# Node base beside two graph layers: one piece per pair of edge chunks, or two halves

## The chip, the cores and the metric

The kernel runs on one core of a Trainium2 chip. The metric is the time on the device in microseconds (us), the median of the runs. Engines: PE (matmuls), DVE (vector), ACT (scalar), POOL (GpSimd, which here issues indirect DMAs), SP (issues plain DMAs).

## What is computed

A chain of four graph layers over 100000 nodes with 16 features and 50000 edges sorted by target. Each layer adds its result to `x` and takes `h = max(layernorm(x), 0)`. What matters here is the third layer's node part and the fourth layer.

```python
f = B + x * (1.0 - x / K) * (x / C - 1.0)            # layer 2, per node
...
out = x @ root_w + root_b                            # layer 3, per node: "root"
out = out.at[dst].add(msg)
...
h = jnp.maximum(_layernorm(x, axis=-1), 0.0)         # layer 4: three graph convolutions
msg = h[src] * norm[:, None]
out = jax.ops.segment_sum(msg, dst, num_segments=n)
```

## The kernel before

The program is a row of stages (`gnn`), each with its own blocks per engine, closed by `end_stage`, a barrier of all engines: setup, features, attention, message sum, edge layer, `gcn_first`, `gcn_next` with W = 16, `gcn_next` with W = 32, `node_gcn`. Work on edges goes in 28 chunks of 14 x 128 edges, two chunks per pass of a loop (k = 0, the even one, and k = 1, the odd one; 14 passes i). The three edge stages of layer 4 follow one scheme:

- POOL (`gather_rows`, L1254) issues 14 indirect DMAs per chunk. It waits first for the chunk's index tile (`idx_in`) and for the row buffer to be free (`used`); there are two buffers of each.
- DVE adds the rows, does the chunk's arithmetic, and scans the sums of edges with the same target (`runs.scan`, L113 and L116).
- ACT makes the index tile for the same buffer one pass ahead (`place_indices`, L1262), spreads the scan's mask (L122) and copies the scanned rows for the store (`runs.place`, L128), all in the order of its program.
- SP stores each chunk's rows (L134) after `place`.
- At the end, DVE makes the sums that cross lanes (`lanes.vector`, L214 to L227), and POOL adds them to the stored table (`add_lane_carries`, L142), when all stores have landed.

In `gcn_first`, DVE runs per chunk: x3 (L1211), a layernorm (`centre`, `scale_relu`), y (L1218), scan. ACT makes one square root per chunk (L1165) ahead of the index tile. In `gcn_next`, `aggregate` (DVE, L1369 and L1371) is followed by PE's transposes (L1342), ACT's copy of them (`turned`, L1320), the index tile, PE's matmuls (L1347, L1348), and `finish` (DVE, L1380, then the scan). DVE's order there is: `aggregate` of chunk 2i+1, `finish` of 2i, node base, `aggregate` of 2i+2, `finish` of 2i+1.

`NodeBase` is work on the nodes that the layers' edge work doesn't need: it runs beside `gcn_first` (first half of the nodes) and `gcn_next` with W = 16 (second half), one block of 28 x 128 nodes per pass, and leaves `nbase` and `ndinv` for the last stage. Its parts:

- `load` (SP, L1427): three tiles, behind the stores of the pass before, and not before the DVE has used the last ones.
- `vector` (DVE, L1460 to L1481): x1 and its layernorm, the polynomial of layer 2, x2 (L1475); then from `centre` of x2 on a second layernorm, to `h2` (L1481). It needs three square roots of ACT on the way.
- `scalar` (ACT, L1434, L1436): the three roots, each when DVE has its variance, then the copy of the turned h2.
- `tensor` (PE, L1443, L1448): transposes of h2, then the root matmuls.
- `finish` (DVE, L1488): nbase = x2 + the matmuls' result.

Before, `vector`, `scalar` and `tensor` all stand in the even half of a pass (k = 0), after the chunk's own work, and `finish` at the end of the odd half.

Of the kernel before, what the change touches and what calls it, by code (L numbers as in the profile page):

```python
# [16 lines left out]
ALU = mybir.AluOpType  # L17
ACT = mybir.ActivationFunctionType
# [6 lines left out]
D = 16  # L25
# [60 lines left out]
def is_first(i):  # L86

    return isinstance(i, int) and i == 0
# [63 lines left out]
def over(ap, w):  # L152

    return ap.rearrange("p (n o) -> p n o", o=1).to_broadcast([ap.shape[0], ap.shape[1], w])
# [968 lines left out]
def gcn_first(core, io, d, m, lanes, base, qf, dinv, y0, nbase, ndinv):  # L1123


    nc, sem = core.nc, core.sem
    ctx, sb, ps = stage(core)
    runs = Runs(core, sb, "gf_", D, m["run_mask"])
    node = NodeBase(core, io, d, sb, ps, "gf_", nbase, ndinv, 0)
    NC = NT // G  # L1130
    at_f, next_f, not_end = sb("gf_at_f", [P, ET], I32), sb("gf_next_f", [P, ET], I32), sb("gf_not_end", [P, ET])
    chunk_from, upto = sb("gf_chunk_from", [1, EC], I32), sb("gf_upto", [1, NC], I32)
    below, covered = sb("gf_below", [1, NC, EC]), sb("gf_covered", [1, NC])
    ends_loaded, ends_own, node_own = sem("gf_ends_loaded"), sem("gf_ends_own"), sem("gf_node_own")
    idx, rows = sb("gf_idx", [P, 2, G], I32), sb("gf_rows", [P, 2, G, D])
    x3, xc, sq, h = (sb(f"gf_{n}", [P, G, D]) for n in ("x3", "xc", "sq", "h"))
    s, var, root, rs = sb("gf_s", [P, G]), sb("gf_var", [P, 2, G]), sb("gf_root", [P, 2, G]), sb("gf_rs", [P, G])
    p_lane = ps("p_gf_lane", [P, 512])
    two = lambda name: [sem(f"{name}{k}") for k in range(2)]
    lanes_ready, lanes_turned = sem("gf_lanes_in"), sem("gf_lanes_turned")  # L1140
    carry_in, carried = sem("gf_carry_in"), sem("gf_carried")
    idx_in, got, used = sem("gf_idx_in"), two("gf_got"), sem("gf_used")
    var_in, root_in, own, end_own = sem("gf_var_in"), sem("gf_root_in"), sem("gf_own"), sem("gf_end_own")
    LOOP = EC // 2
    with ctx, nc.Block() as block:
        @block.sync
        def _(sp):
            node.begin(sp)
            for dst, src in ((at_f, "dst_f"), (next_f, "next_f"), (chunk_from, "dst_from"), (upto, "upto")):
                sp.dma_start(dst[:], io[src]).then_inc(ends_loaded, DMA)  # L1150
            store_runs(sp, d["t3a"], runs, node)

        @block.gpsimd
        def _(pool):
            gather_rows(core, pool, d["t2"], idx, rows, idx_in, used, got)
            add_lane_carries(core, pool, d["t3a"], lanes, D, runs.stored, carry_in, carried)

        @block.scalar
        def _(act):
            for k in range(2):  # L1160
                place_indices(nc, act, 0, k, qf, idx, idx_in, got)
            for i, last in passes(act, LOOP, last_apart=True):
                for k in range(2):
                    act.wait_ge(var_in, 2 * i + k + 1)
                    nc.scalar.activation(root[:, k], var[:, k], ACT.Sqrt).then_inc(root_in, 1)  # L1165
                    if not last:
                        place_indices(nc, act, i + 1, k, qf, idx, idx_in, got)
                    runs.spread_mask(act, 2 * i + k, k)
                    if k or not is_first(i):
                        runs.place(act, 2 * i + k - 1, i if k else i - 1, 1 - k)  # L1170
                    if k == 0:
                        node.scalar(act, i)
            runs.place(act, EC - 1, LOOP - 1, 1)

        @block.tensor
        def _(pe):
            for i, _ in passes(pe, LOOP):
                node.tensor(pe, i, m["ident"][:])
            lanes.tensor(pe, D, True, p_lane, lanes_ready, lanes_turned)

        @block.vector
        def _(v):
            tt = nc.vector.tensor_tensor
            runs.clear(v)
            node.clear()
            v.sem_inc(used, 2)
            st = Steps(v, own, STEPS_GF)
            node_st = Steps(v, node_own, STEPS_NB)

            def final_rows():  # L1190

                e = Steps(v, ends_own)
                v.wait_ge(ends_loaded, 4 * DMA)
                e.did(tt(not_end[:], at_f[:], next_f[:], ALU.is_equal))
                over_chunks = chunk_from[:].rearrange("p (o e) -> p o e", o=1).to_broadcast([1, NC, EC])
                e.did(tt(below[:], over_chunks, over(upto[:], EC), ALU.is_lt))
                e.wait()
                e.did(nc.vector.scalar_tensor_tensor(m["end_f"][:], not_end[:], float(FAR), at_f[:], ALU.mult, ALU.add))
                e.did(nc.vector.tensor_reduce(covered[:], below[:], AX.X, ALU.add))
                e.wait()  # L1200
                e.did(nc.vector.tensor_scalar(m["need"][:], covered[:], 1.0, None, ALU.max))
                e.wait()

            for i, _ in passes(v, LOOP):
                if is_first(i):
                    final_rows()
                st.start_pass(i)
                for k in range(2):
                    c, at = 2 * i + k, cols(i * (2 * G) + k * G, G)
                    v.wait_ge(got[k], (i + 1) * (G * DMA))  # L1210
                    tt(x3[:], base[:, at, :], rows[:, k], ALU.add).then_inc(used, 1)  # L1211
                    v.wait_ge(used, c + 3)
                    centre(nc, st, x3[:], xc[:], sq[:], s[:], var[:, k], var_in)
                    v.wait_ge(root_in, c + 1)
                    scale_relu(nc, st, root[:, k], rs[:], xc[:], h[:])
                    st.wait()
                    adds = run_adds(y0, c)
                    st.did(tt(adds[:, :, 1:G + 1].rearrange("p w t -> p t w"), h[:], over(dinv[:, at], D), ALU.mult))  # L1218
                    runs.free(v, c)
                    st.wait()  # L1220
                    runs.scan(v, adds, c, k)
                    if k == 0:
                        node.vector(v, node_st, i)
                    else:
                        node.finish(v, i)
                st.end_pass()
            v.wait_ge(runs.scanned, 2 * EC)
            lanes.vector(Steps(v, end_own), runs.sums, D, True, p_lane, lanes_ready, lanes_turned, carry_in)

# [41 lines left out]
def gcn_next(core, io, d, m, lanes, W, weights, bias, table, sums_d, y, y_out, qf, dinv, nbase=None, ndinv=None):  # L1271


    nc, sem = core.nc, core.sem
# [20 lines left out]
    LOOP = EC // 2  # L1295
    NG = len(groups)
    with ctx, nc.Block() as block:
# [14 lines left out]
        def _(act):  # L1312
            for k in range(2):
                place_indices(nc, act, 0, k, qf, idx, idx_in, got)
            for i, last in passes(act, LOOP, last_apart=True):
                for k in range(2):
# [10 lines left out]
                    if k or not is_first(i):  # L1327
                        runs.place(act, 2 * i + k - 1, i if k else i - 1, 1 - k)
                    if node and k == 0:
                        node.scalar(act, i)  # L1330
            runs.place(act, EC - 1, LOOP - 1, 1)

        @block.tensor
        def _(pe):
            pe.wait_ge(consts, 2 * DMA)
            pe.wait_ge(ones_in, 1)
            for i, _ in passes(pe, LOOP):
                for k in range(2):
# [9 lines left out]
                        mm = nc.tensor.matmul(p_out[q][:, 0:n * W2], turned[0:n * W, k, q, :], wt[0:n * W, 0:n * W2],  # L1348
                                              start=False, stop=True)
                    mm.then_inc(out_in, 1)  # L1350
                    if node and k == 0:
                        node.tensor(pe, i, m["ident"][:])
            lanes.tensor(pe, W2, True, p_lane, lanes_ready, lanes_turned)

# [1 line left out]
        def _(v):  # L1356
# [29 lines left out]
            for i, last in passes(v, LOOP, last_apart=True):  # L1386
                aggregate(i, 1, 2 * i + 1)
                finish(i, 0, 2 * i)
                if node:
                    node.vector(v, node_st, i)  # L1390
                if not last:
                    aggregate(i + 1, 0, 2 * i + 2)
                finish(i, 1, 2 * i + 1)
                if node:
                    node.finish(v, i)
            v.wait_ge(runs.scanned, 2 * EC)
            lanes.vector(Steps(v, end_own), runs.sums, W2, True, p_lane, lanes_ready, lanes_turned, carry_in)

# [1 line left out]
class NodeBase:  # L1400
# [25 lines left out]
            rows = src[0:NP, :].rearrange("(c p j) w -> p c j w", p=P, j=G)  # L1426
            sp.dma_start(dst[:].rearrange("p (c j) w -> p c j w", j=G), rows[:, at, :, :]).then_inc(self.rows_in, DMA)  # L1427

    def scalar(self, act, i):
        if is_first(i):  # L1430
            act.wait_ge(self.ones_in, 1)
        for r in range(3):
            act.wait_ge(self.var_in, 3 * i + r + 1)
            self.nc.scalar.activation(self.root[:, r], self.var[:, r], ACT.Sqrt).then_inc(self.root_in, 1)  # L1434
        act.wait_ge(self.turn_in, i + 1)
        self.nc.scalar.copy(self.turned[0:TG * D], self.p_turn[:]).then_inc(self.turned_in, 1)  # L1436

# [16 lines left out]
    def vector(self, v, st, i):  # L1454
# [18 lines left out]
        st.did(tt(self.t3[:], self.t1[:], self.t2[:], ALU.mult))  # L1473
        st.wait()
        tt(self.x2[:], self.x2[:], self.t3[:], ALU.add).then_inc(self.used, 1)  # L1475
        v.wait_ge(self.used, i + 1)
        centre(nc, st, self.x2[:], self.xc[:], self.sq[:], self.s[:], self.var[:, 2], self.var_in)
        v.wait_ge(self.root_in, 3 * i + 3)
        st.did(nc.vector.reciprocal(self.rs[:], self.root[:, 2]))
        st.wait()  # L1480
        stt(self.h2[:], self.xc[:], 0.0, over(self.rs[:], D), ALU.max, ALU.mult).then_inc(self.h_in, 1)  # L1481
        v.wait_ge(self.h_in, i + 1)
        st.end_pass()

# [483 lines left out]
```

## Time and profile before

| | us |
|---|---|
| median of 3 runs | 6228.9 |
| runs | 6217.71 to 6233.73 |
| profiled execution | 6227.99 |
| its span | 6226.2 |
| PE / DVE / ACT / POOL busy | 2870.9 / 3963.1 / 1389.0 / 4533.0 |

A row of a timeline gives the start, the duration, the engine, the line, the operation and its output and inputs; in brackets, how long the engine had been idle and what ended that. "issue" is time in which the engine waited for nothing that the profile shows. A row of waits gives the instruction that waited, what it waited for, the total, how many times, and the longest. Tiles `gf_...` belong to the first layer's stage, `g_...` to the other two; `..nb_..` to the node base.

### The profile page before, as it was taken

To read this page: it belongs to the slowest core of one execution; us is meant where nothing else is said; L and a number is where in the kernel's file an instruction comes from. 1 tells how busy PE (TensorE), PEld (TensorE's weight loads), DVE (VectorE), ACT (ScalarE), POOL (GpSimd) and SP (SyncE) were. 2 spreads that over 40 slices of the span, in tenths; PEclk is the share of its full clock that TensorE was granted. 3 is DMA by queue.
4 is the path that set the end of the run, shared out by engine and by line. 5 is a ranking of instruction groups with operands and counts; after the bars stand their busy time and mean duration, and the time that the engine had idled before them with its cause. 6 is when DMAs were issued, how large, how long until landed. Compare 5 with 4: busy or idle time off the path is not lost. (4 is left out here: it accounts for less than half of the span.)

```text
span 6226.2 us, 55884 instructions
## 1 busy us (share of the span) xinstructions
PE 2870.9 (46%) x11892; PEld 1764.9 (28%) x11892; DVE 3963.1 (64%) x7151; ACT 1389.0 (22%) x3014; POOL 4533.0 (73%) x4040
## 2 busy tenths in 40 slices
PE   0766667667661110101017781001233345539998
PEld 0444444444441010101015550000111122224444
DVE  7988888888887555555537774554444333238886
ACT  1443343343341000000000000100111111115555
POOL 0777777777776888888867766776767577778883
PEclk9999999999999999999999999999999999999999
DMA  5222222222222222222210102222222122245552
GB/s 220 64 53 52 49 53 52 49 53 52 49 53 55 36 28 35 28 35 28 35 8 16 17 16 27 36 31 26 35 36 36 25 36 36 38 125 153 160 150 84
DMA packets 443730, 337.73 MB, mean 54 GB/s; under 512 B 291024, under 2 KB 397761, under 8 KB 443039
## 3 DMA queue, kind: packets, MB, share of 16 engines
q0 software_dynamic: 178432, 81.58, 13.0%
q1 hardware_dynamic: 211192, 232.33, 11.7%
q10 hardware_dynamic: 54054, 23.29, 1.3%
q14 instruction: 38, 0.30, 0.0%
q8 instruction: 14, 0.23, 0.0%
HBM read 190.56 MB, written 152.56 MB: 55 GB/s over the span
## 5 line engine op out<-in xcount | busy, mean ns | idle before, releaser
L613 PE MATMUL p_w<-att_ef,att_w 17*128 17x512 f32 x784 | 704.2, 1075 | 382.9 <-DMA att_ef<-in_ef_t 249.0
L827 POOL DMA_INDIRECT l_nodes<-ms_total,ms_to x392 | 615.3, 1570 | 133.2 <-issue 121.5
L560 POOL DMA_INDIRECT att_xsr<-x_and_h,att_xsi x392 | 429.2, 1095 | 266.0 <-DMA att_xsi<-in_src_s 147.1
L578 POOL DMA_INDIRECT att_nodes<-att_rows,att_end x392 | 491.6, 1254 | 127.1 <-issue 125.4
L858 PE MATMUL p_ms<-one_only,ms_same_before 128*128 128x49 bf16 x392 | 85.5, 218 | 1073.7 <-DVE ms_same_before L947 1073.7
L569 POOL DMA_INDIRECT att_xdr<-in_x,att_xdi x392 | 477.3, 1218 | 119.5 <-issue 119.2
L1254 POOL DMA_INDIRECT g_rows<-t3a_rows,g_idx x392 | 398.4, 1016 | 175.9 <-issue 121.2
L1612 POOL DMA_INDIRECT final_nodes<-fs_rows,end_f x392 | 419.3, 1070 | 119.5 <-issue 119.5
L812 POOL DMA_INDIRECT ms_a<-att_nodes,ms_idx x392 | 401.9, 1025 | 138.1 <-issue 104.6
L1254 POOL DMA_INDIRECT g_rows<-t3b_rows,g_idx x392 | 402.4, 1027 | 135.9 <-issue 125.5
L1254 POOL DMA_INDIRECT gf_rows<-t_rows,gf_idx x392 | 390.2, 995 | 133.8 <-issue 124.9
L1023 POOL DMA_INDIRECT el_rows<-l_nodes,el_idx x392 | 377.7, 964 | 139.1 <-issue 123.5
L1369 DVE TENSOR_TENSOR g_a<-g_rows,y 128x224 f32<-128x224 f32 (+1 forms) x56 | 40.7, 726 | 645.1 <-DMA g_rows<-t3b_rows,g_idx 380.1
L613 PEld LDWEIGHTS p_w<-att_ef,att_w 17*128 17x128 f32 x784 | 243.2, 325 | 702.1 <-DVE att_mxv L725 354.2
L1060 PE MATMUL p_el_w<-el_edge_w,el_ea 9*128 9x256 f32 x784 | 354.5, 640 | 110.6 <-DVE el_prod L1102 110.6
L858 PEld LDWEIGHTS p_ms<-one_only,ms_same_before 128*128 128x128 bf16 x392 | 46.3, 118 | 1081.1 <-DVE ms_same_before L947 1081.1
L622 PEld LDWEIGHTS p_att_out<-att_sel,att_ratio 128*128 128x128 f32 x1568 | 346.4, 333 | 15.5 <-issue 11.7
L622 PE MATMUL p_att_out<-att_sel,att_ratio 128*128 128x16 f32 x1568 | 336.8, 365 | 15.3 <-DVE att_ratio L706 15.3
L646 ACT COPY att_hs<-att_xsr 128x256 f32<-128x256 f32 x392 | 129.3, 400 | 853.1 <-DMA att_xsr<-x_and_h,att_xsi 851.6
L604 PE MATMUL p_hb<-ident,att_hs 128*128 128x128 f32 x784 | 192.9, 427 | 260.8 <-ACT att_hs L646 260.7
L1060 PEld LDWEIGHTS p_el_w<-el_edge_w,el_ea 9*128 9x128 f32 x784 | 251.1, 328 | 203.5 <-DVE el_prod L1102 130.1
L725 DVE TENSOR_TENSOR att_mxv<-p_w,att_hb 128x1024 f32<-128x1024 f32 x196 | 236.9, 1220 | 55.0 <-DVE att_num L748 37.4
(335 smaller groups left out, 7842.9 us busy)
## 6 DMA issues: line engine op xcount, KB each, us to landing
final_nodes<-att_zeros SPq DMA_DIRECT2D x98, 512.0 KB, 2.7
ng_f<-final_nodes SPq DMA_DIRECT2D x56, 896.0 KB, 6.4
ms_srow<-in_src_rows SPq DMA_DIRECT2D x28, 896.0 KB
x_and_h<-ft_row ACTq DMA_DIRECT2D x14, 896.0 KB, 3.6
att_pen<-pen_row SPq DMA_DIRECT2D x98, 128.0 KB, 3.2
t3c_rows<-g_row SPq DMA_DIRECT2D x28, 448.0 KB
fs_rows<-t3c_rows POOLq DMA_DIRECT2D x28, 448.0 KB, 5.6
ft_x<-in_x SPq DMA_DIRECT2D x14, 448.0 KB
```

Source lines behind the costliest of these rows:

```text
L560: nc.gpsimd.indirect_dma_start(out=xs_rows[:, k, t, :], out_offset=None, in_=d["xh"][:, :], in_offset=bass.IndirectOffsetOnAxis(ap=xs_idx[ ...
L569: nc.gpsimd.indirect_dma_start(out=xd_rows[:, k, t, :], out_offset=None, in_=io["x"][:, :], in_offset=bass.IndirectOffsetOnAxis(ap=xd_idx[ ...
L578: nc.gpsimd.indirect_dma_start(out=d["a0"][:, :], out_offset=bass.IndirectOffsetOnAxis(ap=end_idx[:, k, t:t + 1], axis=0), in_=rows[:, k, ...
L613: mm = nc.tensor.matmul(p_w[u][:, q, :], weights[:, (2 * q + u) * P:(2 * q + u + 1) * P], ef[:, k, :], start=True, stop=True)
L622: mm = nc.tensor.matmul(p_out[:, t, :], ratio[:, u, t * P:(t + 1) * P], sel[:], start=(u == 0), stop=(u == 1))
L725: tt(mxv[:, u, 1:3], p_w[u][:], hb[:, u:u + 1].to_broadcast([P, 2, W]), ALU.mult).then_inc(x_done, 1)
L812: nc.gpsimd.indirect_dma_start(out=a0r[:, k, t, :], out_offset=None, in_=d["a0"][:, :], in_offset=bass.IndirectOffsetOnAxis(ap=idx[:, k, t ...
L827: nc.gpsimd.indirect_dma_start(out=d["a1"][:, :], out_offset=bass.IndirectOffsetOnAxis(ap=to_idx[:, g, t:t + 1], axis=0), in_=total[:, g, ...
L1023: nc.gpsimd.indirect_dma_start(out=rows[:, k, t, :], out_offset=None, in_=d["a1"][:, :], in_offset=bass.IndirectOffsetOnAxis(ap=idx[:, k, ...
L1060: mm = nc.tensor.matmul(p_w[(k * NW + q) % 3][:, j * D * D:(j + 1) * D * D], ea[:, k, 2 * q + j, :], edge_w[:], start=True, stop=True)
L1254: nc.gpsimd.indirect_dma_start(out=rows[:, k, t, :], out_offset=None, in_=table[:, :], in_offset=bass.IndirectOffsetOnAxis(ap=idx[:, k, t: ...
L1612: nc.gpsimd.indirect_dma_start(out=d["f"][:, :], out_offset=bass.IndirectOffsetOnAxis(ap=m["end_f"][:, e * G + t:e * G + t + 1], axis=0), ...
```

## The change

The node base of a pass is cut behind x2. The first part (`vector`, two roots) stays in the even half of the pass; the rest, from `centre` of x2 to `h2`, becomes `second` and stands after the odd chunk's scan. ACT's third root and the copy of the turned h2 (`scalar_turned`) move to the odd half, and so does `node.tensor` on PE in `gcn_next`. In `gcn_first` PE has only the node base, so nothing changes there. `finish` moves from the end of a pass to the even half of the next pass, ahead of `vector`, and runs once more after the loop. Instructions, tiles, semaphores and loads are the same.

```diff
--- before.py
+++ after.py
@@ -1169,7 +1169,10 @@
                     if k or not is_first(i):
                         runs.place(act, 2 * i + k - 1, i if k else i - 1, 1 - k)
                     if k == 0:
-                        node.scalar(act, i)
+                        node.scalar(act, i, 0, 2)
+                    else:
+                        node.scalar(act, i, 2, 3)
+                        node.scalar_turned(act, i)
             runs.place(act, EC - 1, LOOP - 1, 1)
 
         @block.tensor
@@ -1220,10 +1223,13 @@
                     st.wait()
                     runs.scan(v, adds, c, k)
                     if k == 0:
+                        if not is_first(i):
+                            node.finish(v, i - 1)
                         node.vector(v, node_st, i)
                     else:
-                        node.finish(v, i)
+                        node.second(v, node_st, i)
                 st.end_pass()
+            node.finish(v, LOOP - 1)
             v.wait_ge(runs.scanned, 2 * EC)
             lanes.vector(Steps(v, end_own), runs.sums, D, True, p_lane, lanes_ready, lanes_turned, carry_in)
 
@@ -1327,7 +1333,10 @@
                     if k or not is_first(i):
                         runs.place(act, 2 * i + k - 1, i if k else i - 1, 1 - k)
                     if node and k == 0:
-                        node.scalar(act, i)
+                        node.scalar(act, i, 0, 2)
+                    elif node:
+                        node.scalar(act, i, 2, 3)
+                        node.scalar_turned(act, i)
             runs.place(act, EC - 1, LOOP - 1, 1)
 
         @block.tensor
@@ -1348,7 +1357,7 @@
                         mm = nc.tensor.matmul(p_out[q][:, 0:n * W2], turned[0:n * W, k, q, :], wt[0:n * W, 0:n * W2],
                                               start=False, stop=True)
                     mm.then_inc(out_in, 1)
-                    if node and k == 0:
+                    if node and k == 1:
                         node.tensor(pe, i, m["ident"][:])
             lanes.tensor(pe, W2, True, p_lane, lanes_ready, lanes_turned)
 
@@ -1387,12 +1396,16 @@
                 aggregate(i, 1, 2 * i + 1)
                 finish(i, 0, 2 * i)
                 if node:
+                    if not is_first(i):
+                        node.finish(v, i - 1)
                     node.vector(v, node_st, i)
                 if not last:
                     aggregate(i + 1, 0, 2 * i + 2)
                 finish(i, 1, 2 * i + 1)
                 if node:
-                    node.finish(v, i)
+                    node.second(v, node_st, i)
+            if node:
+                node.finish(v, LOOP - 1)
             v.wait_ge(runs.scanned, 2 * EC)
             lanes.vector(Steps(v, end_own), runs.sums, W2, True, p_lane, lanes_ready, lanes_turned, carry_in)
 
@@ -1426,12 +1439,14 @@
             rows = src[0:NP, :].rearrange("(c p j) w -> p c j w", p=P, j=G)
             sp.dma_start(dst[:].rearrange("p (c j) w -> p c j w", j=G), rows[:, at, :, :]).then_inc(self.rows_in, DMA)
 
-    def scalar(self, act, i):
+    def scalar(self, act, i, first, last):
+        for r in range(first, last):
+            act.wait_ge(self.var_in, 3 * i + r + 1)
+            self.nc.scalar.activation(self.root[:, r], self.var[:, r], ACT.Sqrt).then_inc(self.root_in, 1)
+
+    def scalar_turned(self, act, i):
         if is_first(i):
             act.wait_ge(self.ones_in, 1)
-        for r in range(3):
-            act.wait_ge(self.var_in, 3 * i + r + 1)
-            self.nc.scalar.activation(self.root[:, r], self.var[:, r], ACT.Sqrt).then_inc(self.root_in, 1)
         act.wait_ge(self.turn_in, i + 1)
         self.nc.scalar.copy(self.turned[0:TG * D], self.p_turn[:]).then_inc(self.turned_in, 1)
 
@@ -1473,12 +1488,16 @@
         st.did(tt(self.t3[:], self.t1[:], self.t2[:], ALU.mult))
         st.wait()
         tt(self.x2[:], self.x2[:], self.t3[:], ALU.add).then_inc(self.used, 1)
+
+    def second(self, v, st, i):
+
+        nc = self.nc
         v.wait_ge(self.used, i + 1)
         centre(nc, st, self.x2[:], self.xc[:], self.sq[:], self.s[:], self.var[:, 2], self.var_in)
         v.wait_ge(self.root_in, 3 * i + 3)
         st.did(nc.vector.reciprocal(self.rs[:], self.root[:, 2]))
         st.wait()
-        stt(self.h2[:], self.xc[:], 0.0, over(self.rs[:], D), ALU.max, ALU.mult).then_inc(self.h_in, 1)
+        nc.vector.scalar_tensor_tensor(self.h2[:], self.xc[:], 0.0, over(self.rs[:], D), ALU.max, ALU.mult).then_inc(self.h_in, 1)
         v.wait_ge(self.h_in, i + 1)
         st.end_pass()
```

## Rows read from the trace of the kernel before

**Rows 1.** The gathers' line in three stages: stretch, length, POOL busy (instructions), clock, DMA.

```profile
3759.40:4273.40 514.00, 389.07 (x392) 1.00 0.24 32
...
4298.60:4862.60 564.00, 397.47 (x391) 1.00 0.24 34
...
4907.60:5434.60 527.00, 401.49 (x391) 1.00 0.28 35
```

**Rows 2.** Waits in the second layer's stage: who for whom, total, times, longest.

```profile
POOL g_rows L1254 <- issue: 121.5, 379, 2.4
...
POOL g_rows L1254 <- ACT g_idx L1262: 45.3, 13, 4.8
```

**Rows 3.** Waits in the first layer's stage.

```profile
POOL gf_rows L1254 <- issue: 124.9, 391, 2.3
```

**Rows 4.** Timeline of POOL, second layer: start, us, instruction, [idle before].

```profile
4576.70 0.95 POOL L1254 DMA_INDIRECT g_rows<-t3a_rows,g_idx  x1 [0.30 <-issue]
...
4579.21 0.94 POOL L1254 DMA_INDIRECT g_rows<-t3a_rows,g_idx  x1 [0.30 <-issue]
...
4600.53 0.95 POOL L1254 DMA_INDIRECT g_rows<-t3a_rows,g_idx  x1 [4.83 <-ACT g_idx L1262]
```

**Rows 5.** Timeline of DVE, the same pair of chunks.

```profile
4579.76 0.54 DVE L1369 TENSOR_TENSOR g_a<-g_rows,y 128x224 f32<-128x224 f32 x1 [13.62 <-DMA g_rows<-t3a_rows,g_idx]
...
4580.83 0.91 DVE L1380 SCALAR_TENSOR_TENSOR y<-g_p_out,dinv 128x224 f32 x2
...
4583.18 0.60 DVE L1460 TENSOR_TENSOR g_nb_x<-g_nb_x,g_nb_a 128x448 f32<-128x448 f32 x1
...
4590.80 0.62 DVE L161 TENSOR_REDUCE g_nb_s<-g_nb_x 128x28 f32<-128x448 f32 x1
...
4594.26 0.62 DVE L1481 SCALAR_TENSOR_TENSOR g_nb_h<-g_nb_xc,g_nb_rs 128x448 f32<-128x448 f32 x1
```

**Rows 6.** Timeline of ACT, the same pair.

```profile
4586.65 0.23 ACT L1434 ACTIVATE g_nb_root<-g_nb_var 128x28 f32<-128x28 f32 x1 [2.37 <-DVE g_nb_var L174]
...
4596.08 0.59 ACT L1436 COPY g_nb_turned<-g_nb_p_turn 112x512 f32<-112x512 f32 x1 [2.21 <-PE g_nb_p_turn L1443]
...
4599.49 0.20 ACT L1262 CAST g_idx<-qf 128x14 int32 x1
```

**Rows 7.** Timeline of DVE, end of the second layer.

```profile
4865.35 0.54 DVE L1369 TENSOR_TENSOR g_a<-g_rows,y 128x224 f32<-128x224 f32 x1 [13.28 <-DMA g_rows<-t3a_rows,g_idx]
...
4889.29 0.91 DVE L1380 SCALAR_TENSOR_TENSOR y<-g_p_out,dinv 128x224 f32<-128x224 f32 x2 [9.17 <-PE g_p_out L1348]
...
4891.53 0.60 DVE L1488 TENSOR_TENSOR node_base<-g_nb_x,g_nb_p_lin 128x448 f32<-128x448 f32 x1
...
4893.84 0.25 DVE L227 TENSOR_SCALAR lane_carry<-g_p_lane,head 128x32 f32<-128x32 f32 x1 [0.40 <-PE g_p_lane L206]
```

**Rows 8.** Timeline of DVE, last pair of the first layer.

```profile
4267.48 0.63 DVE L1460 TENSOR_TENSOR gf_nb_x<-gf_nb_x,gf_nb_a 128x448 f32<-128x448 f32 x1 [4.44 <-DMA gf_nb_a<-l_nodes]
...
4279.32 0.39 DVE L1211 TENSOR_TENSOR gf_x<-base,gf_rows 128x224 f32<-128x224 f32 x1 [0.16 <-DVE gf_nb_h L1481]
```

**Rows 9.** Timeline of ACT, last pair of the first layer.

```profile
4260.81 0.56 ACT L128 COPY gf_row<-gf_sums 128x224 f32<-128x224 f32 x1
...
4284.33 0.57 ACT L128 COPY gf_row<-gf_sums 128x224 f32<-128x224 f32 x1 [1.72 <-DVE gf_sums L116]
```

**Rows 10.** Timeline of ACT, end of the second layer.

```profile
4884.47 0.37 ACT L1320 COPY g_turned<-g_p_turn 112x256 f32<-112x256 f32 x1 [2.57 <-PE g_p_turn L1342]
...
4891.65 0.96 ACT L128 COPY g_row<-g_sums 128x448 f32<-128x448 f32 x1 [5.47 <-DVE g_sums L116]
```

**Rows 11.** Timeline of POOL, end of the second layer.

```profile
4895.59 1.61 POOL L142 DMA_INDIRECT t3b_rows<-lane_carry,head_row  x1 [32.02 <-DMA t3b_rows<-g_row]
```

**Rows 12.** Timeline of POOL, end of the first layer.

```profile
4273.35 1.19 POOL L1254 DMA_INDIRECT gf_rows<-t_rows,gf_idx  x1 [0.30 <-issue]
...
4287.66 1.60 POOL L142 DMA_INDIRECT t3a_rows<-lane_carry,head_row  x1 [13.12 <-DMA t3a_rows<-gf_row]
```

## The prediction

> **What bounds the kernel now.** The program is a row of stages with a barrier between them, so a stage is judged alone and what it saves reaches the end. I first read the busy time in the three stretches in which POOL issues the edge gathers at L1254 (28 chunks of 14 indirect DMAs each), then the waits in the two stages that the change touches, then the timelines of one pair of chunks, then the two stage ends.
>
> The stretches last 514.0 us in the first graph layer, 564.0 in the second and 527.0 in the third [rows 1]. They issue the same number of gathers, and the third carries no node base, so the second is the odd one. Its waits say why: besides 121.5 us of the usual gap between issues, POOL waits 45.3 us, in 13 pieces, for `g_idx`, the index copy that ACT makes [rows 2]. Busy 397.5, gaps 121.5 and this 45.3 make 564.3: the stretch is fully told. The first layer has only the gap, 124.9 us over 391 issues [rows 3]: POOL runs there without a stop, and nothing on DVE, ACT or PE can shorten that stretch.
>
> The timeline shows the mechanism. The last gather of a chunk is issued at 4576.70, its rows are used at 4579.76, 3.06 us later; the next wait on the index is 4.83 us, before 4600.53 [rows 4, 5]. DVE runs the node base in one piece from 4583.18 until `nb_h2` ends at 4594.88 [rows 5]. ACT sits in order in `node.scalar`: square root at 4586.65, a third root, the copy of the turned tile at 4596.08, and only after that, and after PE's transposes queued behind the node matmuls, the index copy at 4599.49 [rows 6]. So the odd chunk's index waits for the whole node base and its trip through PE and ACT.
>
> **What the change does to a pair of the second layer.** No instruction is added or removed; the order changes. I count from the moment at which a chunk's rows are first used (DVE L1369). POOL begins the next chunk 1.81 us before that (4576.70 + 1.25 against 4579.76 [rows 4, 5]) and needs 14 x 1.25 = 17.5 us for it, so it asks for the index after that at +15.7.
>
> Odd chunk: aggregate until `finish` begins, 1.07; `finish` until the node work, 2.35 [rows 5]; then the moved `node.finish` of the pair before, 0.60 [rows 7], whose matmuls ran half a pair ago; the first half starts at +4.0. Its second root starts 3.47 after that (4583.18 to 4586.65 [rows 5, 6]) and takes 0.23, so ACT is free at +7.7, and PE has turned the chunk long before, since the node matmuls are no longer ahead of it. The index stands at about +8.2 and POOL could start 1.04 later (4599.49 to 4600.53), at +9.3: 6.4 us of slack where there was a wait.
>
> Even chunk: here the second half now sits, so this is the place where the stall could go. Aggregate and `finish` 3.42; second half from 4590.80 to 4594.88, 4.08, so `nb_h2` ends at +7.5 [rows 5]; from there to the index copy 4.61 (4594.88 to 4599.49, with PE's node matmuls and the chunk's transposes in it [rows 5, 6]), so +12.1; POOL could start at +13.2. It asks at +15.7. **The cover is 2.5 us**; each us beyond it costs 13 us, one per pair.
>
> SP: the loads of the next node tiles are queued behind the store of the odd chunk, which waits for `place`, which ACT now runs after the index copy at about +12.9. From `place` to the first use of the loads the first layer needs 6.67 us, where DVE does wait for them (4260.81 to 4267.48 [rows 8, 9]); here they land by +19.6, and the first half wants them at 17.5 + 4.0 = +21.5. Another 2 us of cover; beyond it the delay falls on the odd chunk's side, which has 6.4.
>
> So all 13 waits go: 45.3 less the ordinary gap of 0.30 each, **-41.4 us**. What is late next is POOL itself: the stretch becomes 564.0 - 41.4 = 522.6, between its two neighbours.
>
> **The first layer's pairs** stay at POOL's pace. DVE has 5.0 us per chunk (4279.32 to 4284.33 [rows 8, 9]), 7.6 + 4.1 of node base, 0.6 of `node.finish` and 4.4 of waiting for loads in 36.7 us (514.0 / 14). The even chunk's index follows its own root some 3 us after landing, and ACT has left `scalar_turned` of the pair before by 5.0 + 4.08 + 1.20 + 0.59 = 10.9 us after the odd landing, 6.6 before the next one. Price 0; if that cover went, 14 us for each us.
>
> **The two stage ends** do change, since the last second half now stands between the last chunk and the lane sums. Second layer: landing at 4865.35, POOL's closing add at 4895.59, 30.24 later, because `finish` of the last chunk came only at 4889.29 [rows 7, 10, 11]. Afterwards: ACT free at +7.7, `finish` 4.82 after its copy (4884.47 to 4889.29), +12.5, when DVE has just left the first half (4.0 + 7.62 = 11.6); +2.24 to its end; +4.08 of second half, 18.8; at most 4.61 until the node matmuls are done, 23.4; `node.finish` to the lane carry 2.31 + 0.25, +26.0. The store path (18.8 + 1.20 + 0.59 until `place`, then 3.94 as now) ends at 24.6, earlier. **-4.2 us.** First layer: the last chunk lands at 4273.35 + 3.06 = 4276.4, plus 0.2 because that issue took 1.19; DVE, now free then, is done with it at 4281.6, not 4284.3; second half 4285.7, node matmuls 4290.3, carry 4292.9, against the add at 4287.66 [rows 12]. **+5.2 us.** Together +1.0.
>
> Unknown: how long the issues themselves take when they no longer pause. The busy sum at L1254 is 389.1, 397.5 and 401.5 us in three stages with other vector work beside them [rows 1]. I keep 397.5, as the vector work stays the same; the ends are -8 and, taking the same distance upward, +9.
>
> Sum: -41.4 + 1.0 = -40.4. The profiled execution took 6227.99 us (span 6226.2), the median of the runs is 6228.9, so they agree: 6227.99 - 40.4 = 6187.6. I take **6187 us**.
>
> **Rivals.**
> 1. *Part of the stall returns at the even chunk* (0.06). The cover there is the smallest of all, 2.5 us, and the sum is made of times when DVE and PE were differently filled. A path 1 to 2 us longer than the cover costs 13 to 26 us: 6200 to 6213. For it: a fetch gap of over 2 us occurs in a gather loop (longest issue gap 2.4 [rows 2]). Against: such a gap appears in few pairs, and on POOL itself it adds cover.
> 2. *The stall only changes its chunk* (0.05): the even index comes 2.5 + 3.2 us late in each pair (41.4 / 13 = 3.2), all that was saved goes again, and the time is 6229. That is also the case in which the change doesn't do what it says. Against it: every piece of the path is read from a row.
> 3. *Slower* (0.03), the same mechanism further on: ACT, in order, holds the even index behind root, turned copy and PE's matmuls. From 5.7 us beyond the sum above (POOL able to start at +18.9 only) it costs more than it saves. If PE came to the even chunk two trips of a copy and its matmuls (4.82 each [rows 7, 10]) later than counted, it would be 9.6 - 2.5 = 7.1 us in each pair: 6187 + 13 x 7.1 = 6279. Against: PE has nothing else queued there; the odd chunk's matmuls ended half a pair before.
> 4. *POOL's issues get longer beside vector work that used to fall into its pauses* (0.03). That is the aggregate at L1369, 0.54 us per pair, 7 us in all if POOL stood still for it: 6194. Against: the gather issued at 4579.21, beside the aggregate at 4579.76, took 0.94 us, no more than others [rows 4, 5]. The Trainium skill, SBUF — State Buffer, section Who interferes with whom, says that VectorE and GpSimd share a port pair which one of them holds for a whole instruction, and that a vector instruction with two SBUF inputs contends with a GpSimd instruction that reads SBUF. By that rule the issue would have been held up; the trace disagrees for this instruction.
>
> **How the numbers follow.** The forecast has 0.83. Its own spread is the issues' -8 and +9, some 3 us for the stage ends and the runs' own -11 to +5 around the median; the low end is 6173, the high one 6206, which takes in rival 4 and half of rival 1. About 0.3% (19 us) is what a measurement of this kernel can tell from no change: faster by more means under 6210. Forecast, rival 4 and nearly all of rival 1 give 0.91; within 0.3%: 0.06; slower: 0.03.
>
> **What would show it.** Right: no wait of POOL for `g_idx` in the second layer, its stretch 515 to 532 us, the first layer's still near 514 with the gap alone; POOL's pause before the closing add 28 us in place of 32 in the second layer [rows 11] and 18 in place of 13 in the first [rows 12]; ACT's index copies at +8 and +12. Wrong: any `g_idx` row among POOL's waits, above all at even chunks; a busy sum at L1254 over 406; a new wait of POOL in the first layer.

## The result, and the profile after

The changed kernel takes 6177.1 us (median of 6 runs, 6169.3 to 6182.6) where the kernel before, measured with it, takes 6227.9: a ratio of 0.992, 95% interval 0.9908 to 0.9933. The profiled execution took 6169.3 us, its span is 6167.5.

The line of the gathers (L1260 now) in the three stages, the stretch in which it runs, its length and POOL's busy time in it:

```profile
3747.00:4261.80 514.80, 390.04 (x392) 1.00 0.24 32
4292.10:4809.70 517.60, 389.16 (x391) 1.00 0.25 36
4851.50:5377.70 526.20, 400.79 (x392) 1.00 0.28 35
```

Against [rows 1] the second layer lost 46.4 us; the first and the third stand where they stood. POOL's waits:

```profile
POOL t3b_rows L142 <- DVE lane_carry L227: 28.7, 1, 28.7
...
POOL t3a_rows L142 <- DVE lane_carry L227: 18.1, 1, 18.1
...
POOL g_rows L1260 <- ACT g_idx L1268: 3.7, 12, 0.3
```

The row of 45.3 us [rows 2] has become twelve waits of 0.3, the ordinary gap between two issues. The pause before the closing add grew from 13.1 to 18.1 us in the first layer and shrank from 32.0 to 28.7 in the second; in both it is now DVE's lane carry, not a store, that ends it.

One pair of the second layer and its end, DVE, then ACT, then POOL:

```profile
4516.02 0.54 DVE L1378 TENSOR_TENSOR g_a<-g_rows,y 128x224 f32<-128x224 f32 x1 [11.90 <-DMA g_rows<-t3a_rows,g_idx]
...
4533.04 0.53 DVE L1378 TENSOR_TENSOR g_a<-g_rows,y 128x224 f32<-128x224 f32 x1 [5.35 <-DMA g_rows<-t3a_rows,g_idx]
...
4539.81 0.62 DVE L1500 SCALAR_TENSOR_TENSOR g_nb_h<-g_nb_xc,g_nb_rs 128x448 f32<-128x448 f32 x1
...
4813.48 0.53 DVE L1378 TENSOR_TENSOR g_a<-g_rows,y 128x224 f32<-128x224 f32 x1 [11.46 <-DMA g_rows<-t3a_rows,g_idx]
...
4825.67 0.91 DVE L1389 SCALAR_TENSOR_TENSOR y<-g_p_out,dinv 128x224 f32<-128x224 f32 x2 [0.82 <-PE g_p_out L1357]
...
4838.30 0.25 DVE L227 TENSOR_SCALAR lane_carry<-g_p_lane,head 128x32 f32<-128x32 f32 x1 [0.41 <-PE g_p_lane L206]
```

```profile
4524.02 0.20 ACT L1268 CAST g_idx<-qf 128x14 int32 x1
...
4545.05 0.21 ACT L1268 CAST g_idx<-qf 128x14 int32 x1
```

```profile
4261.79 1.19 POOL L1260 DMA_INDIRECT gf_rows<-t_rows,gf_idx  x1 [0.30 <-issue]
4281.10 1.60 POOL L142 DMA_INDIRECT t3a_rows<-lane_carry,head_row  x1 [18.12 <-DVE lane_carry L227]
...
4531.31 0.94 POOL L1260 DMA_INDIRECT g_rows<-t3a_rows,g_idx  x1 [0.30 <-issue]
...
4549.40 0.95 POOL L1260 DMA_INDIRECT g_rows<-t3a_rows,g_idx  x1 [0.30 <-issue]
...
4809.73 0.94 POOL L1260 DMA_INDIRECT g_rows<-t3a_rows,g_idx  x1 [0.30 <-issue]
4839.41 1.61 POOL L142 DMA_INDIRECT t3b_rows<-lane_carry,head_row  x1 [28.75 <-DVE lane_carry L227]
```

The odd chunk's rows are used at 4516.02 and its index copy begins at 4524.02, +8.0 (it was +19.7 [rows 5, 6]). For the even chunk, 4533.04 to 4545.05 is +12.0; POOL began the next chunk at 4531.31 and wants that index 17.5 later, at 4548.8, +15.8. So the cover is 15.8 - 12.0 - 1.04 = 2.7 us at the even pitch of 1.25 us. The issue that needs the index in fact began at 4549.40, as two issues ahead of it took longer; by that row POOL had 3.3 us in hand (4549.40 - 4545.05 - 1.04). At the end of the layer, landing to closing add is 4839.41 - 4813.48 = 25.9 us.

From the first gather of the first layer to the first of the third is 1148.2 us before (4907.6 - 3759.4 [rows 1]) and 1104.5 after (4851.5 - 3747.0): the stretches that the change touches give **43.7 us**. Below, "the touched stretches" is this measure.

### The profile page after: what moved, and what is told of

Read it like the earlier page. It is cut to its first block and busy times, and to the rows that moved or that the text cites. A ratio compares the mean times of both kernels' runs of the same rounds, so it can differ in the third digit from the quotient of the medians.

```text
span 6167.5 us, 55870 instructions
## 1 busy us (share of the span) xinstructions
PE 2873.7 (47%) x11892; PEld 1762.6 (29%) x11892; DVE 3960.2 (64%) x7151; ACT 1386.3 (22%) x3014; POOL 4509.4 (73%) x4040
## 3 DMA queue, kind: packets, MB, share of 16 engines
q0 software_dynamic: 178432, 81.58, 13.1%
## 5 line engine op out<-in xcount | busy, mean ns | idle before, releaser
L1260 POOL DMA_INDIRECT g_rows<-t3b_rows,g_idx x392 | 401.8, 1025 | 135.9 <-issue 125.4
L812 POOL DMA_INDIRECT ms_a<-att_nodes,ms_idx x392 | 396.7, 1012 | 138.2 <-issue 104.5
L1260 POOL DMA_INDIRECT g_rows<-t3a_rows,g_idx x392 | 390.1, 995 | 137.8 <-issue 124.8
L1260 POOL DMA_INDIRECT gf_rows<-t_rows,gf_idx x392 | 391.2, 998 | 133.7 <-issue 124.7
```

The lines of the kernel that those rows point to most:

```text
L812: nc.gpsimd.indirect_dma_start(out=a0r[:, k, t, :], out_offset=None, in_=d["a0"][:, :], in_offset=bass.IndirectOffsetOnAxis(ap=idx[:, k, t ...
L1260: nc.gpsimd.indirect_dma_start(out=rows[:, k, t, :], out_offset=None, in_=table[:, :], in_offset=bass.IndirectOffsetOnAxis(ap=idx[:, k, t: ...
```

## The experiments

Theory: the index copy was late because ACT and PE, which work in order, had the node base's third root, turned copy and matmuls queued ahead of the odd chunk. Rivals: DVE's long piece itself held POOL; the first layer gains too; the cover at the even chunk is not there.

| kernel | first layer | gap | second layer | of it busy | waits for `g_idx` | gap | touched | ratio to before |
|---|---|---|---|---|---|---|---|---|
| before | 514.0 | 25.2 | 564.0 | 397.5 | 45.3 | 45.0 | 1148.2 | |
| after | 514.8 | 30.3 | 517.6 | 389.2 | 3.7 | 41.8 | 1104.5 | 0.992 |
| second_only | 513.3 | 25.3 | 519.3 | 390.9 | 4.3 | 42.0 | 1099.9 | 0.9918 |
| first_only | 512.9 | 30.1 | 563.5 | 397.1 | 45.5 | 45.3 | 1151.8 | 1.0007 |
| order_only | 514.0 | 25.2 | 516.4 | 391.5 | 3.4 | 36.8 | 1092.4 | 0.9908 |
| roots_stay | 514.3 | 25.1 | 516.5 | 391.6 | 4.6 | 40.2 | 1096.1 | |
| late3 | 512.9 | 30.2 | 525.0 | 398.1 | 7.0 | 43.4 | 1111.5 | |
| late9 | 513.4 | 30.2 | 545.1 | 396.1 | 31.3 | 50.0 | 1138.7 | |
| finish_moved | 514.1 | 25.3 | 571.8 | 396.7 | 54.1 | 45.6 | 1156.8 | |
| order_load | 514.1 | 22.5 | 515.5 | 390.6 | 3.0 | 36.8 | 1088.9 | 0.9904 |

(us; a stretch is from a layer's first gather to its last, a gap from there to the next layer's first. The waits include 0.3 for each issue that the profile puts under this name. The kernel before takes 6187 to 6228 us from one chip to the next, so times are compared on one chip and otherwise by these stretches. In the two kernels profiled twice, the changed one and order_load, the touched stretches differ by 0.7 and 3.5 us. Where no ratio stands, there is a single run.)

**Which layer.** Undo the change in `gcn_first`:

```diff
@@ gcn_first, scalar and vector @@
-                        node.scalar(act, i, 0, 2)
-                    else:
-                        node.scalar(act, i, 2, 3)
+                        node.scalar(act, i, 0, 3)
                         node.scalar_turned(act, i)
...
-                        if not is_first(i):
-                            node.finish(v, i - 1)
                         node.vector(v, node_st, i)
-                    else:
                         node.second(v, node_st, i)
+                    else:
+                        node.finish(v, i)
...
-            node.finish(v, LOOP - 1)
```

> The change in the second layer alone, the first layer as before. Theory: the whole gain is here: no g_idx wait, stretch 518 us, closing pause 28.7; the first layer's closing pause is 13 again and not 18; time 6172 us, 5 below the changed kernel. Rival (part of the gain, some 7 us beyond the stretches, comes from the first layer or from the program's layout): time 6179 or more.

Measured: ratio 0.9918 (0.9902 to 0.9935). Its waits:

```profile
POOL t3b_rows L142 <- DVE lane_carry L227: 29.1, 1, 29.1
...
POOL t3a_rows L142 <- DMA t3a_rows<-gf_row: 13.1, 1, 13.1
...
POOL g_rows L1256 <- ACT g_idx L1264: 4.3, 14, 0.3
```

And the other way round, the same lines of `gcn_next` undone, with PE's node work back in the even half:

```diff
@@ gcn_next, tensor @@
-                    if node and k == 1:
+                    if node and k == 0:
                         node.tensor(pe, i, m["ident"][:])
```

> The change in the first layer alone, the second layer as before. Theory: nothing gained, the first layer's stretch stays 514 to 515 us and its closing pause grows from 13 to 18, the second layer keeps 45 us of g_idx waits: time 6233 us, 5 above the kernel before. Rival (the first layer gains too): time below 6225.

Measured: ratio 1.0007 (0.9997 to 1.0016), the touched stretches 3.6 us longer.

```profile
POOL g_rows L1260 <- ACT g_idx L1268: 45.5, 13, 4.8
...
POOL t3a_rows L142 <- DVE lane_carry L227: 18.1, 1, 18.1
```

The first layer contributes nothing but 5 us more at its end. The whole gain is the second layer's.

**Which move.** In the second layer ACT and PE keep the new order, but DVE runs the node base in one piece again (the first layer as before):

```diff
@@ gcn_next, vector @@
                 if node:
-                    if not is_first(i):
-                        node.finish(v, i - 1)
                     node.vector(v, node_st, i)
+                    node.second(v, node_st, i)
...
                 if node:
-                    node.second(v, node_st, i)
-            if node:
-                node.finish(v, LOOP - 1)
+                    node.finish(v, i)
```

> Second layer only: ACT's third root and copy of the turned tile, and PE's node work, stand in the odd half, but DVE runs the node base in one piece as before; the first layer is as before. Theory (the index was late because ACT and PE had the node work queued ahead of the odd chunk): no wait of POOL for g_idx, the second layer's stretch 517 to 523 us, the first layer's closing pause of POOL 13 us as before, the second's 25 us, time 6168 us, some 9 below the changed kernel. Rival (DVE's long piece itself holds POOL, so that the cut on DVE is what gained): the 45 us of waits stay, stretch 564, time near 6228.

Measured: ratio 0.9908 (0.9892 to 0.9925); the touched stretches are 12.1 us shorter than with the change.

```profile
POOL t3b_rows L142 <- DVE lane_carry L227: 23.9, 1, 23.9
...
POOL t3a_rows L142 <- DMA t3a_rows<-gf_row: 13.1, 1, 13.1
...
POOL g_rows L1256 <- ACT g_idx L1264: 3.4, 11, 0.3
```

The cut on DVE earns nothing: the waits are gone without it, and without it both stage ends are shorter. What gained is the order on ACT and PE. A last step along this line leaves the third root in the even half too:

```diff
@@ gcn_next, scalar, against order_only @@
                     if node and k == 0:
-                        node.scalar(act, i, 0, 2)
+                        node.scalar(act, i, 0, 3)
                     elif node:
-                        node.scalar(act, i, 2, 3)
                         node.scalar_turned(act, i)
```

> As order_only, but all three roots stay in the even half on ACT; only the copy of the turned tile and PE's node work are in the odd half. Theory with PE's trip as the main part: the odd index then stands 14.5 us after the landing (third root 13.9 after it by the rows of before) and POOL could start at 15.5, when it asks at 15.7: g_idx waits 0 to 13 us in all, stretch 518 to 530. Rival (the third root itself is what holds the index): waits of 40 us or more, stretch 560.

Measured: no wait; stretch 516.5. One odd chunk on DVE, and on ACT:

```profile
4465.58 0.53 DVE L1373 TENSOR_TENSOR g_a<-g_rows,y 128x224 f32<-128x224 f32 x1 [13.61 <-DMA g_rows<-t3a_rows,g_idx]
```

```profile
4479.40 0.23 ACT L1437 ACTIVATE g_nb_root<-g_nb_var 128x28 f32<-128x28 f32 x1 [6.71 <-DVE g_nb_var L174]
...
4479.78 0.20 ACT L1264 CAST g_idx<-qf 128x14 int32 x1
```

The index stands at +14.2 and is still in time. ACT may wait for all three roots; what it may not do is wait for the trip of `nb_h2` through PE as well.

**How large is the cover?** The changed kernel with more vector work ahead of `nb_h2`, three and nine operations:

```diff
@@ gcn_next, vector (the count of its steps; 9 in late9) @@
-            node_st = Steps(v, node_own, STEPS_NB)
+            node_st = Steps(v, node_own, STEPS_NB + 3)
...
@@ NodeBase.second (range(9) in late9) @@
+        if self.first:
+            for _ in range(3):
+                st.did(nc.vector.tensor_tensor(self.sq[:], self.xc[:], self.xc[:], ALU.mult))
+                st.wait()
```

> The changed kernel with three more vector operations of 0.66 us (2.0 us) ahead of nb_h2 in the second layer, so that the even index comes 2.0 us later. Theory (cover of 2.5 to 2.7 us at the even chunk): no new wait, stretch 518 to 520; the closing pause grows by 2.0. Rival (no cover, the path is already the bound): 13 x 2.0 = 26 us more in the stretch.

Measured: no wait beyond 0.3, so 2.0 us are covered; but the stretch is 525.0, not 518 to 520, as the issues themselves became longer (busy 398.1 against 389.2).

> The same with nine more operations, 5.9 us. Theory (cover 2.7): 5.9 - 2.7 = 3.2 us in each of 13 pairs, g_idx waits of 42 us or so, stretch 560 us, about the kernel before. Rival without any cover: 77 us, stretch 595; rival with a cover like the odd chunk's 6.4: no wait.

Measured: the waits return, but shorter than expected. POOL's in the view of waits, then rows of POOL, DVE and ACT of one pair:

```profile
POOL g_rows L1260 <- ACT g_idx L1268: 31.3, 24, 2.3
```

```profile
4534.15 1.25 POOL L1260 DMA_INDIRECT g_rows<-t3a_rows,g_idx  x1 [0.30 <-issue]
4535.71 1.01 POOL L1260 DMA_INDIRECT g_rows<-t3a_rows,g_idx  x1 [0.30 <-issue]
...
4545.52 1.02 POOL L1260 DMA_INDIRECT g_rows<-t3a_rows,g_idx  x1 [2.34 <-ACT g_idx L1268]
```

```profile
4526.52 0.53 DVE L1378 TENSOR_TENSOR g_a<-g_rows,y 128x224 f32<-128x224 f32 x1 [5.33 <-DMA g_rows<-t3a_rows,g_idx]
```

```profile
4544.48 0.21 ACT L1268 CAST g_idx<-qf 128x14 int32 x1
```

The index comes at +18.0, 6.0 later than in the changed kernel, and POOL waits 2.34 - 0.30 = 2.0 us: 3.9 of the 6.0 were covered, not 2.7. The other 1.2 us are POOL's own: issues that take longer than 0.94 us make it ask later. Half of that is there in the changed kernel already (4549.40, not 4548.8); the other half comes from the issues beside the added operations, 1.0 to 1.25 us each. The cover is real, and beyond it the price is one stall per pair, as the prediction had it.

**Is `finish` on the path, and does it lengthen issues?** The kernel before with `node.finish` alone moved in `gcn_next`:

```diff
                 if node:
+                    if not is_first(i):
+                        node.finish(v, i - 1)
                     node.vector(v, node_st, i)
...
-                if node:
-                    node.finish(v, i)
+            if node:
+                node.finish(v, LOOP - 1)
```

> The kernel before with only node.finish moved in the second layer (to the even half of the next pass). Theory on the waits: they stay at 45 us, as finish is not on the index's path. Theory on the issues' lengths (L1488 beside POOL makes 13 issues 0.8 us longer): the busy sum at the gathers' line falls from 397.5 to some 388. Rival (the scan, or the fixed place of POOL's restart beside it, makes them long): the sum stays at 397.

Measured: the waits grew.

```profile
POOL g_rows L1254 <- ACT g_idx L1262: 54.1, 13, 4.8
```

The expectation on the waits was wrong. Placed ahead of `vector`, `finish` puts off all of the node base by 0.7 us, and in this kernel the whole node base is on the index's path: 54.1 - 45.3 = 8.8 us, 0.68 in each of 13 pairs. That fits the path that the prediction gave. The busy sum stayed (396.7): L1488 is not what makes issues long.

**The loads earlier.** order_only, with SP issuing the next node loads between the two stores of a pass:

```diff
@@ store_runs, against order_only @@
-    for i, _ in passes(sp, EC // 2):
-        if node:
-            node.load(sp, i)
-        for k in range(2):
-            runs.store(sp, table, 2 * i + k, k)
+    if node:
+        node.load(sp, 0)
+    for i, last in passes(sp, EC // 2, last_apart=True):
+        runs.store(sp, table, 2 * i, 0)
+        if node and not last:
+            node.load(sp, i + 1)
+        runs.store(sp, table, 2 * i + 1, 1)
```

> order_only, with the loads of the next node block issued on SP between the two stores of a pass, not after both. Theory: DVE no longer waits 4.4 us per pair for loads in the first layer, which frees the last chunk there by about 2.9 us: its closing pause 10 us in place of 13, stretches 514 and 518, time 6165 us, 12 below the changed kernel and about 1% below the kernel before. Rival (loads beside the first store delay it or the gathers): no gain over order_only, 6168 or more.

Measured: ratio 0.9904 (0.9886 to 0.9922); the first layer's pause is 10.3, and DVE's 13 waits for the loads there, 55.6 us in the kernel before, are gone.

```profile
POOL t3b_rows L142 <- DVE lane_carry L227: 23.9, 1, 23.9
...
POOL t3a_rows L142 <- DVE lane_carry L227: 10.3, 1, 10.3
```

Its touched stretches are 3.5 us shorter than those of order_only, no more than the two profiles of one kernel differ, and the intervals of the two ratios overlap: that it beats order_only is not shown. That it beats the changed kernel was tried on one chip, with the kernel before beside both:

> The changed kernel once more, beside the kernel before on one chip. Theory (the 7 us by which the medians differ more than the touched stretches are scatter of stages that the change doesn't touch): from the first gather of the first layer to the first of the third 1104 to 1106 us again, 43 to 44 less than before, and a ratio near 0.993. Rival (the change gains something outside these stretches): a ratio of 0.992 or less and again some 7 us more than the stretches.

> order_load once more beside the changed kernel on the same chip: 1089 us in the stretches, 15 less than the changed kernel, so a time some 15 us (0.25%) below it. Rival (its lead is scatter of that session): within 5 us of it.

Measured: the changed kernel 6138.7 us, ratio 0.9925 (0.9913 to 0.9937), touched stretches 1105.2; order_load 6123.1 us, ratio 0.9901 (0.9889 to 0.9914), touched stretches 1085.4; before 6186.9. The second expectation held: 15.6 us between the two. The first is undecided: the ratio lies between the two rivals' values.

## Why the prediction came out as it did

- **The waits.** Forecast -41.4, all 13 pieces gone: so it was (the twelve of 0.3 that are left are the ordinary gap), and the index stands at +8.0 and +12.0 where +8.2 and +12.1 were worked out. The cover of 2.5 us at the even chunk was 2.7 by the same count, and 3.3 by the row at 4549.40. The loads that SP issues later cost nothing in the second layer, as forecast: DVE does not wait for them there.
- **The stage ends.** First layer +5.2 forecast, +5.1 measured (gap 25.2 to 30.3). Second layer -4.2 forecast, -3.2 measured in the gap, although landing to closing add is 25.9, as forecast (26.0): the other 1 us is that the last gather's rows landed 3.8 us after its issue began (4809.73 to 4813.48) and not 2.7.
- **The term that was mis-sized** is the issues' length. "I keep 397.5, as the vector work stays the same" was wrong: the sum became 389.2, 8.3 us less, the low end of its range; longer gaps in the loop took 3.3 back (121.5 to 124.8). So the second layer gave 46.4, not 41.4. The vector work did stay the same; what changed is when it falls beside an issue (last section).
- **Rival 4's evidence was no test.** The issue at 4579.21 began before the aggregate at 4579.76, and an issue that comes first isn't held up (rows of the last section); so the row could not tell. The price stayed small, and the balance went the other way.
- **What it never asked** is which of the three moves earns the gain. It priced the change as a whole; order_only, without the cut on DVE in the second layer and with nothing changed in the first, is 12 us shorter over the two layers (1104.5 against 1092.4). The cut that gives the change its name earns nothing.
- **The total.** The touched stretches gave -43.7 where -40.4 was the sum. The medians differ by 50.8 (48.2 on the other chip, where the stretches give 43.0). In the profiled executions the rest of the difference lies in stages that the change doesn't touch: the first layer began 12.4 us earlier (3747.0, not 3759.4). One profile can't carry that: second_only, first_only, order_only and roots_stay, which are the same ahead of the first layer and ran on one chip, began it at 3740.8 to 3752.1. For second_only and order_only the medians differ from the kernel before by 2.5 and 2.7 us more than the stretches do; for the changed kernel by 7.1 and 5.2. Whether some 5 us of it are more than scatter stays open; 43.7 lies within both intervals (0.9930).

## What to carry to other kernels

When an engine with a queue of gathers starves, look at what the engine that makes its indices has ahead of them in program order, and move that behind; cutting the work itself may not be needed. Cost the stage's last pass by itself: work moved behind the last chunk stands between it and the closing step. Instructions that never waited can change their length when a stall goes, as engines then meet at other moments: here the issues gave 8.3 us.

## What the runs showed of the hardware

An issue of these gathers on POOL takes 0.94 us, unless it begins while DVE is inside an operation with two inputs in SBUF. Kernel before, DVE and POOL at one scan:

```profile
4564.48 1.16 DVE L116 TENSOR_TENSOR_SCAN g_sums<-g_mask,y 128x480 f32<-128x480 f32 x1
```

```profile
4564.62 1.77 POOL L1254 DMA_INDIRECT g_rows<-t3a_rows,g_idx  x1 [0.31 <-issue]
```

Changed kernel, DVE and POOL:

```profile
4518.36 1.16 DVE L116 TENSOR_TENSOR_SCAN g_sums<-g_mask,y 128x480 f32<-128x480 f32 x1
...
4536.38 0.59 DVE L161 TENSOR_REDUCE g_nb_s<-g_nb_x 128x28 f32<-128x448 f32 x1
...
4537.66 0.62 DVE L170 TENSOR_TENSOR g_nb_sq<-g_nb_xc 128x448 f32<-128x448 f32 x1
```

```profile
4518.23 0.94 POOL L1260 DMA_INDIRECT g_rows<-t3a_rows,g_idx  x1 [0.30 <-issue]
...
4536.49 0.94 POOL L1260 DMA_INDIRECT g_rows<-t3a_rows,g_idx  x1 [0.30 <-issue]
4537.74 1.36 POOL L1260 DMA_INDIRECT g_rows<-t3a_rows,g_idx  x1 [0.30 <-issue]
```

The issue that begins 0.14 us into the scan ends 0.75 after it (4566.39 against 4565.64). The one that begins 0.13 before a scan takes 0.94. The one inside L170, the square of `xc`, ends 0.82 after it; the one inside a reduction, with one input, takes 0.94. Over the second layer of the kernel before, of the changed one and of order_only, and the first layer of the changed one, 221 issues begin at least 0.08 us inside an operation with two SBUF inputs that has over 0.25 us to run: each ends 0.70 to 0.83 us after it. The 72 that begin so inside a reduction, or inside an operation with one input in PSUM (L1389 and L1507 of the changed kernel), all take 0.94 or 0.95. In all, 1106 begin while no operation with two SBUF inputs runs, and none takes over 1.03. The Trainium skill, SBUF — State Buffer, section Who interferes with whom, has a rule for this: a vector instruction with two SBUF inputs contends with a GpSimd instruction that reads SBUF, over a port pair that is an exclusive lock, and the order of issue decides which of the two blocks. These rows agree where the issue comes second, and where it comes first they show it unharmed; the prediction, which by that rule would have had the first one held up, read it the wrong way round. That the vector operation blocks when it comes second they do not show: in the second layers of these three kernels 50 scans begin with over 0.2 us of an issue still to run, and each takes 1.16 us, as the scan at 4564.48 does, which began ahead of its issue.

In the kernel before, the issue that met the odd chunk's scan took some 0.8 us longer in 13 of 13 pairs, 10 us in all, as it does in first_only and finish_moved. In the changed kernel only one of the 13 scans does this. The table fits that: a busy sum of 397.5, 397.1 and 396.7 in these three kernels, which wait at the odd chunk's index, of 389 to 392 in those that don't wait. late3 (398.1) and late9 (396.1) are no evidence here, as they add vector work: in late9, 53 issues begin beside the added operations and take 6.8 us more in all, and only one of the 13 odd scans lengthens an issue, although POOL waits there too. That the restart of POOL at the index is what brings issue and scan together in every pair of the kernel before was argued from this, not tried by itself.
